# Key-tile sums and half of h_cols on GpSimd, with a rearranged start and end, in an attention and product-key MoE block

## The chip, the cores and the metric

One Trainium2 chip. The program runs on all eight cores, each with its own 1024 tokens of 128 numbers; nothing is exchanged. The time is the device time of the slowest core in microseconds (us).

## The reference

For each of eight sequences of 1024 tokens, with 128 channels, two heads of 64:

```python
x = x + _layernorm(attn(_layernorm(x)))      # attn: own layernorm with gain and bias, q, k, v,
                                             # q and k divided by their rms per head, softmax(q k^T) v, Wo, bo
x = x + _layernorm(ffn(_layernorm(x)))       # ffn on rows of 1024 = 32 x 32 numbers (8 tokens together)

def kmoe(x_flat, W_router, A, B, scale, bias, d_in1, d_in2, d_out1, d_out2, top_k):
    logits = x_flat @ W_router.T             # 64 experts
    vals, idx = jax.lax.top_k(logits, top_k) # the best two
    probs = jax.nn.softmax(vals, axis=-1)
    xs = x_flat.reshape(-1, d_in1, d_in2)
    Y = jnp.einsum('nkoi,nij,nkpj->nkop', A[idx], xs, B[idx])
    out = jnp.einsum('nkop,nk->nop', Y, probs).reshape(-1, d_out1 * d_out2)
    return out * scale + bias
```

`ffn` is `kmoe` from 32x32 to 64x64, a gelu, and `kmoe` back to 32x32. Everything is float32.

## The kernel before

A core works on eight tiles of 128 tokens (T = 8); TH = 4 tiles are a half. The order of all work is one list, PROGRAM (lines 72 to 92), of words `step.r.i`: step, half r, part i. Each engine goes through the list and executes what it has in each step, in that order, and waits on semaphores for what other engines deliver. So a step that waits holds up all that stands behind it on its engine. PSUM banks are dealt out in turn over the same list; the scores use two pairs of banks, one bank holds the values' sum (O_BANK), one the denominators' (DEN_BANK).

The steps around the change, in order:

- norm1 (VectorE): statistics and rsqrt by a chain of short operations (`rsqrt_begin`, `rsqrt_end`, lines 538 to 549). xnT (TensorE): transposes, copied by ScalarE.
- qkv.0.0 to .7 (line 825): one product of 384 columns per tile, each copied out of PSUM by ScalarE (L369). squares.0.0 to .3 (L394, ScalarE): squares of q and k of two tiles, from SBUF, summed by VectorE (L637). rms.0.i (L642, then the rsqrt chain) and parts.0.i (L650): q and k of four tiles are scaled in SBUF. kT, qT: transposed on TensorE (L832), split in a high half by ScalarE and a low half by VectorE (klT L657, qlT L659).
- keep: dummy products on TensorE (L810), two ahead of qkv.0.0 and one ahead of kT.0.0.
- scores.r.i (L844): for the query half r and key tile i, six products; ScalarE's exponential (L411) writes them to pT, which has four slots (SLOTS). The exponential of tile n waits until slot n - 4 has been read by values and den. values.r.i (L856): adds v times probabilities. den.r.i (L868), i = 0 to 3: adds the columns of two key tiles with a product by ones, for each head and tile of the pair in its own 32 rows.
- dcopy and ocopy (ScalarE) copy both sums. sel.r (L874): four products with a 128x2 matrix (den_pick) bring the denominators to token rows and add their two parts; VectorE inverts (L662). back.r (L881) spreads them, oT (L666, VectorE) multiplies, wo.r (L892) is the output product, in PSUM. norm_y.r and norm2.r (VectorE): two layer norms. xt.r and logits.r (TensorE) follow, then top2, route and the gathers of the feed-forward network.
- tables.0.0 to .6 (`split_tables`, VectorE): the down tables are split in two halves for the later gathers. tables.0.0 and .0.1 are a largest absolute value over 128x2048 (L521) of one table each, and wait for that table's two DMA copies (issued by SP, L345); .2 four short operations; .3 and .5 a scaling (L530); .4 and .6 the remainder, from two SBUF tiles (L534).
- center (VectorE) centers Wo and the bias; then GpSimd splits the biases in seven operations (L765 to L771), wanted by wo.0.
- x_bd.r.0 and .1: ScalarE and GpSimd place half of x each (L307 on GpSimd).
- gelu.r.i (ScalarE), then cols.r.i: gelu's output goes to h_cols in another layout, the lower half by ScalarE (L369), the upper by VectorE (L314), each two copies per step. dlogits.r (L964) needs all of it.
- end.1: VectorE turns the result (L734), takes statistics of four tiles (L554, L557), one rsqrt chain for all four, then normalises two tiles and adds x2, while ScalarE adds the offset to x2 of the other two, which VectorE finishes (L751). SP issues the stores of tiles 0 and 1 (two) and one of tiles 2 and 3, ScalarE the other.

GpSimd's work before: x_bd, the bias split, the sum of the first half's output.

Of the kernel before, what the change touches and what calls it, by code (L numbers as in the profile page):

```python
# [34 lines left out]
SLOTS = 4  # L35
FFN_LOADS = 4 * 16
# [35 lines left out]
for _word in """  # L72
norm1.0.0 norm1.0.1 xnT.0.0 norm1.1.0 keep.0.2 setup.0.0 norm1.1.1 qkv.0.0 qkv.0.1 squares.0.0 qkv.0.2 qkv.0.3 squares.0.1 xnT.0.1 qkv.0.4 rms.0.0
qkv.0.5 parts.0.0 squares.0.2 keep.0.1 kT.0.0 qT.0.0 tables.0.0 qkv.0.6 qkv.0.7 squares.0.3 scores.0.0 rms.0.1 scores.0.1 values.0.0 scores.0.2
scores.0.3 parts.0.1 values.0.1 values.0.2 tables.0.1 tables.0.2 kT.0.1 qT.0.1 den.0.0 den.0.1 center.0.0 scores.0.4 scores.0.5 tables.0.3 values.0.3
values.0.4 scores.0.6 scores.0.7 values.0.5 values.0.6 den.0.2 tables.0.4 den.0.3 tables.0.5 dcopy.0.0 scores.1.0 scores.1.1 tables.0.6 sel.0.0
values.0.7 ocopy.0.0 back.0.0 values.1.0 oT.0.0 wo.0.0 norm_y.0.0 norm_y.0.1 norm_y.0.2 scores.1.2 norm_y.0.3 norm2.0.0 den.1.0 scores.1.3 scores.1.4
norm2.0.1 values.1.1 values.1.2 values.1.3 norm2.0.2 norm2.0.3 values.1.4 den.1.1 scores.1.5 xt.0.0 scores.1.6 scores.1.7 logits.0.0 values.1.5
den.1.2 top2.0.0 prob.0.0 den.1.3 values.1.6 dcopy.1.0 x_bd.0.0 route.0.0 sel.1.0 gather_b.0.0 values.1.7 ocopy.1.0 gather_b.0.1 back.1.0 oT.1.0
gather_b.0.2 gather_b.0.3 wo.1.0 x_bd.0.1 stage1.0.0 norm_y.1.0 norm_y.1.1 slotp.0.0 norm_y.1.2 gather_a.0.0 gather_a.0.1 norm_y.1.3 turn_a.0.0  # L80
stage1.0.1 gather_a.0.2 turn_a.0.1 gather_a.0.3 turn_a.0.2 turn_a.0.3 stage1.0.2 stage1.0.3 stage2.0.0 norm2.1.0 stage2.0.1 gelu.0.0 norm2.1.1
norm2.1.2 cols.0.0 gelu.0.1 stage2.0.2 norm2.1.3 gelu.0.2 xt.1.0 cols.0.1 cols.0.2 logits.1.0 top2.1.0 stage2.0.3 gelu.0.3 prob.1.0 route.1.0 cols.0.3
gather_b.1.0 dlogits.0.0 gather_b.1.1 x_bd.1.0 dlogits.0.1 gather_b.1.2 slotp.1.0 x_bd.1.1 gather_b.1.3 gather_a.1.0 dlogits.0.2 dlogits.0.3
stage1.1.0 top2.0.1 gather_a.1.1 stage1.1.1 prob.0.1 stage1.1.2 turn_a.1.0 route.0.1 gather_a.1.2 gather_a.1.3 dgather_b.0.0 turn_a.1.1 turn_a.1.2
dgather_b.0.1 dgather_b.0.2 dgather_b.0.3 turn_a.1.3 stage2.1.0 spread.0.0 gelu.1.0 dstage1.0.0 cols.1.0 stage1.1.3 stage2.1.1 gelu.1.1 stage2.1.2
stage2.1.3 gelu.1.2 dgather_a.0.0 gelu.1.3 cols.1.1 cols.1.2 dgather_a.0.1 cols.1.3 dgather_a.0.2 dstage1.0.1 dstage1.0.2 dstage1.0.3 dlogits.1.0
dgather_a.0.3 dlogits.1.1 dlogits.1.2 dlogits.1.3 top2.1.1 dstage2.0.0 prob.1.1 dstage2.0.1 dstage2.0.2 route.1.1 dstage2.0.3 end.0.0 spread.1.0
dgather_b.1.0 dgather_a.1.0 end.0.1 dgather_b.1.1 dgather_a.1.1 dgather_b.1.2 dgather_b.1.3 dgather_a.1.2 dgather_a.1.3 dstage1.1.0 dstage1.1.1
dstage1.1.2 dstage1.1.3 dstage2.1.0 dstage2.1.1 end.0.2 dstage2.1.2 dstage2.1.3 end.0.3 end.0.4 end.1.0 end.1.1 end.1.2 end.1.3 end.1.4
""".split():  # L90
    _step, _r, _i = _word.split(".")
    PROGRAM.append((_step, int(_r), int(_i)))
# [69 lines left out]
def build_program(nc, x, w_qkv, w_o_bo, ln_affine, gammas, tables, w_up, w_down, bias_cols, scales, pick_consts, shape_consts, out):  # L162
    with ExitStack() as ctx:
# [116 lines left out]
        def emptied_counts(step, r, i):  # L280
# [3 lines left out]
            if step == "dstage2":  # L284
                return [(S["y_turned"], NTH[step, r, i])]
            if step == "dcopy":
                return [(S["den_copied"], NTH[step, r, i])]
# [781 lines left out]
```

## Time and profile before

| | us |
|---|---|
| median of 3 runs (144.79 to 146.74) | 146.08 |
| the profiled execution, its time | 145.59 |
| its span on the slowest core (core 6) | 143.7 |
| spans of the other cores | 140.6 to 141.9 |

Busy on core 6: TensorE 77% of the span, VectorE 72%, ScalarE 59%, GpSimd 16%. The granted TensorE clock is 0.970 to 0.983 on all cores and below 1.0 only after the last product. A busy share is an average over stages with different limits; the chain of waits tells which engine was waited for in each. Times in the rows are microseconds from the span's start; a row of a timeline has the start, the busy time, the engine, the line, what is written and read, and the number of merged instructions.

### The profile page before, as it was taken

To read this page: it belongs to the slowest core of one execution; us is meant where nothing else is said; L and a number is where in the kernel's file an instruction comes from. 1 tells how busy PE (TensorE), PEld (TensorE's weight loads), DVE (VectorE), ACT (ScalarE), POOL (GpSimd) and SP (SyncE) were. 2 spreads that over 40 slices of the span, in tenths; PEclk is the share of its full clock that TensorE was granted. 3 is DMA by queue.
4 is the path that set the end of the run, shared out by engine and by line. 5 is a ranking of instruction groups with operands and counts; after the bars stand their busy time and mean duration, and the time that the engine had idled before them with its cause. 6 is when DMAs were issued, how large, how long until landed. Compare 5 with 4: busy or idle time off the path is not lost.

```text
span 143.7 us, 4443 instructions; the slowest of 8 cores (140.6 to 143.7 us)
## 1 busy us (share of the span) xinstructions
PE 111.2 (77%) x1857; PEld 66.8 (47%) x1857; DVE 103.4 (72%) x331; ACT 84.8 (59%) x140; POOL 22.4 (16%) x29
## 2 busy tenths in 40 slices
PE   0059587999999999999799966997999776698100
PEld 0025342332245323345666744693869755596000
DVE  0588489999952794528999879888415995997680
ACT  0442869756654454996365999979666921663310
POOL 5000000004990000860000078000000000000300
PEclk9999999999999999999999999999999999999965
DMA  2999999400000000000000000000000000000033
GB/s 77 157 305 244 214 215 220 195 5 0 0 0 0 5 0 2 0 5 0 0 7 0 5 0 0 5 5 0 5 5 0 5 0 5 7 7 5 0 73 73
DMA packets 3011, 6.63 MB, mean 46 GB/s; under 512 B 816, under 2 KB 1840, under 8 KB 2608
## 3 DMA queue, kind: packets, MB, share of 16 engines
q1 hardware_dynamic: 2256, 5.77, 17.1%
q10 hardware_dynamic: 736, 0.59, 1.7%
q8 instruction: 14, 0.23, 0.7%
q14 instruction: 5, 0.04, 0.1%
HBM read 5.84 MB, written 0.52 MB: 44 GB/s over the span
## 4 chain that ended last, share of the span: by engine, by line
PE 60%; DVE 23%; issue 7%; ACT 5%; DMA 3%; DVEq 0%; ACTq 0%
PE psum L856 11%; PE psum L844 8%; PE psum L955 5%; PE psum L868 5%; PE psum L931 4%; PE psum L1001 3%; PE psum L1016 3%; DVE early L711 3%; PE psum L825 3%; DMA xin<-in_x 3%; PE psum L943 3%; DVE ydn L734 2%; DVE late L299 2%; DVE bn L554 2%; PE psum L964 2%
## 5 line engine op out<-in xcount | busy, mean ns | idle before, releaser
L411 ACT ACTIVATE pT<-psum,shift,exp_scale 128x1024 f32<-128x1024 f32 x16 | 18.5, 1202 | 11.7 <-PE psum L844 11.7
L856 PE MATMUL psum<-pT,early 128*64 128x512 f32 x64 | 15.9, 607 | 0.7 <-ACT pT L411 0.7
L307 POOL COPY x_bd<-xt 32x256 f32<-32x256 f32 x16 | 10.8, 672 | 35.4 <-ACT xt L369 34.8
L369 ACT ACTIVATE late<-psum 64x256 f32<-64x256 f32 (+1 forms) x24 | 10.3, 454 | 5.7 <-PE psum L1001 3.4
L369 ACT ACTIVATE x_bd<-xt 32x256 f32<-32x256 f32 x16 | 10.3, 645 | 0.2
L955 PE MATMUL psum<-early,tt 64*64 64x64 f32 x256 | 9.2, 221 | 1.2 <-DVE early L711 1.2
L931 PE MATMUL psum<-up_tab,hot_up 64*128 64x512 f32 x32 | 9.5, 637 | 0.4 <-issue 0.4
L955 PEld LDWEIGHTS psum<-early,tt 64*64 64x64 f32 x256 | 8.1, 135 | 3.1 <-DVE early L711 1.8
L943 PE MATMUL psum<-early,x_bd 64*64 64x64 f32 x256 | 8.6, 220 | 1.1 <-DVE early L705 1.0
L943 PEld LDWEIGHTS psum<-early,x_bd 64*64 64x64 f32 x256 | 8.0, 135 | 2.9 <-issue 2.1
L825 PE MATMUL psum<-wqkv,xnT 128*128 128x384 f32 x16 | 7.8, 631 | 1.6 <-ACT xnT L387 1.6
L705 DVE STREAM_TRANSPOSE early<-psum 128x512 f32<-128x512 f32 x8 | 7.9, 1055 | 1.5 <-PE psum L931 1.5
L724 DVE TENSOR_TENSOR late<-psum,prob_dn 128x512 f32<-128x512 f32 x8 | 5.3, 685 | 4.9 <-PE psum L991 4.7
L818 PE MATMUL psum<-cst,xn 128*128 128x128 f32 x8 | 1.7, 350 | 8.9 <-ACT xn L383 8.9
L1001 PE MATMUL psum<-late,gel 64*64 64x64 f32 x256 | 8.4, 219 | 0.1
L781 POOL TENSOR_TENSOR ydn<-x,ydn 128x512 f32<-128x512 f32 x1 | 1.3, 1261 | 45.0 <-ACT ydn L474 45.0
L711 DVE STREAM_TRANSPOSE early<-rows_a 128x512 f32<-128x512 f32 x8 | 8.0, 1058 | 0.4 <-ACT rows_a L461 0.4
L1001 PEld LDWEIGHTS psum<-late,gel 64*64 64x64 f32 x256 | 7.8, 135 | 0.4 <-issue 0.3
L868 PE MATMUL psum<-pT,ones 128*32 128x512 f32 x64 | 7.9, 600 | 0.0
L1016 PE MATMUL psum<-late 128*32 128x32 f32 x256 | 5.1, 197 | 3.6 <-issue 2.6
L299 DVE COPY late<-psum 64x256 f32<-64x256 f32 x16 | 6.8, 427 | 1.4 <-PE psum L1001 1.1
L468 ACT ACTIVATE gel<-psum 128x512 f32<-128x512 f32 x8 | 4.8, 596 | 4.5 <-PE psum L955 3.6
(153 smaller groups left out, 231.4 us busy)
## 6 DMA issues: line engine op xcount, KB each, us to landing
late<-in_a_down SPq DMA_DIRECT2D x2, 512.0 KB, 12.8
late<-in_b_down SPq DMA_DIRECT2D x2, 512.0 KB, 16.1
wdn<-in_w_down SPq DMA_DIRECT2D x1, 1024.0 KB, 18.7
up_tab<-in_a_up SPq DMA_DIRECT2D x1, 512.0 KB, 7.7
up_tab<-in_b_up SPq DMA_DIRECT2D x1, 512.0 KB, 10.5
xin<-in_x SPq DMA_DIRECT2D x3, 128.0 KB, 4.0
wup<-in_w_up SPq DMA_DIRECT2D x1, 256.0 KB, 16.1
out<-ydn SPq DMA_DIRECT2D x2, 128.0 KB, 2.4
```

Source lines behind the costliest of these rows:

```text
L307: last = copy(x_bd[to:to + G, :, D1 * k:D1 * k + D1].rearrange("j g (a t i) -> j i a t g", a=2, t=TH)[:, i4, :, :, :], src)
L369: return A.activation(dst, src, ACT.Copy)
L411: A.activation(pT[:, n % SLOTS, :, :].rearrange("p h q -> p (h q)"), bank_pair(step, r, i), ACT.Exp, bias=shift[:, 0:1], scale=exp_scale[: ...
L711: V.transpose(up_a[:, :, 16 * i:16 * i + 16].rearrange("q g o -> q o g"), rows_a[:, i % 2, :].rearrange("q (o i) -> q o i", i=D1))\
L825: close(M(begin(step, r, i)[:, 0:3 * C], xnT[:, i * P:(i + 1) * P], wqkv[:, :], start=True, stop=True))
L844: last = M(pair[:, BANK * h:BANK * h + BANK], k[half(h), keys], q[half(h), at], start=n == 0, stop=n == 2)
L856: last = M(bank_at(O_BANK)[half(h), :], vv[:, i, DH * h:DH * h + DH], pT[:, n % SLOTS, h, :], start=i == 0, stop=i == T - 1)
L868: last = M(bank_at(DEN_BANK)[to:to + D1, :], ones[:, :], pT[:, (n + odd) % SLOTS, h, :], start=i == 0, stop=i == TH - 1)
L931: close(M(ring_bank(step, r, i + up), hot_up[r][half(up), :, :, :].rearrange("e s k g -> e (s k g)"), up_tab[table][half(up), at:at + BANK ...
L943: last = M(bank[half(tau), F1 * p:F1 * p + F1], x_bd[half(tau), g, :], up_b[half(tau), g, :], start=True, stop=True)
L955: last = M(bank[half(tau), F1 * p:F1 * p + F1], tt[half(tau), g, :], up_a[half(tau), g, :], start=False, stop=p == CHUNK - 1)
L1001: last = M(bank[half(tau), HT * p:HT * p + HT], gel[r][half(tau), g, :], dn_b[half(tau), g, :, :], start=True, stop=True)
```

## The change

- q, k, v: qkv is replaced by qk.0.i (two tiles, 256 columns each, in one bank) and vv.0.i (v of four tiles in one bank). For the first half (qk.0.0, qk.0.1) q and k stay in PSUM banks 0 and 1: squares and parts read them there. qk.0.2 and .3 are copied out as before.
- Denominators: of the eight key tiles of each query half, tiles 0 to 2 and 3 to 5 are added by GpSimd (steps sum.r.0 to .3, 128x1024 each, into `sums`); den.r.0 multiplies the two sums by ones, den.r.1 tiles 6 and 7. The exponential waits for the addition that has read its slot. sel is four transposes; VectorE adds the four rows by a reduce, then inverts.
- cols: the upper half is placed by GpSimd instead of VectorE. dlogits waits for it.
- end.1: the rsqrt chain is made for tiles 0 and 1 and for 2 and 3, the two chains interleaved; ScalarE adds the offset to x2 of all four tiles, VectorE finishes each with one operation. SP and ScalarE issue two stores each.
- PROGRAM is another order: the keep steps are gone; tables.0.0 stands before kT.0.0, and tables.0.1 and .0.2 before rms.0.1 on VectorE; center before kT.0.1; tables.0.6 after norm2.0.3; later stages are reordered too.

```diff
 for _word in """
-norm1.0.0 norm1.0.1 xnT.0.0 norm1.1.0 keep.0.2 setup.0.0 norm1.1.1 qkv.0.0 qkv.0.1 squares.0.0 qkv.0.2 qkv.0.3 squares.0.1 xnT.0.1 qkv.0.4 rms.0.0
-qkv.0.5 parts.0.0 squares.0.2 keep.0.1 kT.0.0 qT.0.0 tables.0.0 qkv.0.6 qkv.0.7 squares.0.3 scores.0.0 rms.0.1 scores.0.1 values.0.0 scores.0.2
-scores.0.3 parts.0.1 values.0.1 values.0.2 tables.0.1 tables.0.2 kT.0.1 qT.0.1 den.0.0 den.0.1 center.0.0 scores.0.4 scores.0.5 tables.0.3 values.0.3
-values.0.4 scores.0.6 scores.0.7 values.0.5 values.0.6 den.0.2 tables.0.4 den.0.3 tables.0.5 dcopy.0.0 scores.1.0 scores.1.1 tables.0.6 sel.0.0
...
+norm1.0.0 norm1.0.1 norm1.1.0 xnT.0.0 setup.0.0 qk.0.0 squares.0.0 norm1.1.1 squares.0.1 qk.0.1 rms.0.0 parts.0.0 tables.0.0 vv.0.0 xnT.0.1 qk.0.2
+kT.0.0 qT.0.0 tables.0.1 squares.0.2 tables.0.2 qk.0.3 vv.0.1 scores.0.0 squares.0.3 rms.0.1 scores.0.1 sum.0.0 values.0.0 scores.0.2 parts.0.1
+scores.0.3 sum.0.1 center.0.0 values.0.1 values.0.2 kT.0.1 values.0.3 tables.0.3 qT.0.1 tables.0.4 scores.0.4 sum.0.2 scores.0.5 sum.0.3 scores.0.6
+values.0.4 values.0.5 scores.0.7 scores.1.0 values.0.6 values.0.7 den.0.0 tables.0.5 ocopy.0.0 den.0.1 dcopy.0.0 scores.1.1 sel.0.0 sum.1.0 values.1.0
+back.0.0 scores.1.2 oT.0.0 wo.0.0 scores.1.3 scores.1.4 values.1.1 norm_y.0.0 values.1.2 values.1.3 sum.1.1 norm_y.0.1 sum.1.2 scores.1.5 norm_y.0.2
+norm_y.0.3 scores.1.6 norm2.0.0 norm2.0.1 norm2.0.2 values.1.4 norm2.0.3 values.1.5 values.1.6 sum.1.3 xt.0.0 scores.1.7 logits.0.0 den.1.0 tables.0.6
+den.1.1 top2.0.0 route.0.0 prob.0.0 dcopy.1.0 x_bd.0.0 sel.1.0 gather_b.0.0 values.1.7 back.1.0 ocopy.1.0 gather_b.0.1 x_bd.0.1 oT.1.0 gather_b.0.2
...
@@ ScalarE
-                    A.activation(sq[:, :, ts, :], qkv[:, 0:2, ts, :], ACT.Square).then_inc(S["squares_ready"], 1)
+                    if i < 2:
+                        src = filled("qk", 0, i).rearrange("p (t m c) -> p t m c", t=2, m=2)
+                        A.activation(sq[:, :, ts, :].rearrange("p m t c -> p t m c"), src, ACT.Square).then_inc(S["squares_ready"], 1)
...
-                        act.wait_ge(S["den_filled"], NTH["den", before[0], before[1] // 2])
+                        if before[1] < SUMMED:
+                            act.wait_ge(S["sums_ready"], NTH["sum", before[0], SUM_OF[before[1]]])
+                        else:
+                            act.wait_ge(S["den_filled"], NTH["den", before[0], 1])
...
+                        for part in range(2):
+                            act.wait_ge(S["out_ready1"], TH // 2 * (part + 1))
+                            store(act, 1, 1, slice(TH // 2 * part, TH // 2 * part + TH // 2))
@@ VectorE
-                    emptied(V.reciprocal(rden[:, :, :], filled(step, r, i)[:, 0:TH * HEADS].rearrange("p (t h) -> p t h", h=HEADS)))
+                    turned = filled(step, r, i)[:, 0:BANK:D1].rearrange("p (t odd h) -> p t h odd", t=TH, odd=2)
+                    emptied(V.tensor_reduce(den_sum[:, :, :], turned, AX.X, ALU.add))
+                    dve.wait_ge(S["ring_by_D"], EMPTIED[step, r, i]["D"])
+                    V.reciprocal(rden[:, :, :], den_sum[:, :, :]).then_inc(S["rden_ready"], 1)
...
-                elif step == "cols":
-
-                    h_cols_free(dve, r)
-                    dve.wait_ge(S["ring_by_A"], EMPTIED["stage2", r, i]["A"])
-                    place_h(V.tensor_copy, r, i, 1).then_inc(S["h_cols_by_D"], 1)
@@ GpSimd
+                elif step == "sum":
+                    to, n = sums[:, i // 2, :, :], T * r + 3 * (i // 2)
+                    if r == 1 and i == 0:
+                        pool.wait_ge(S["den_filled"], NTH["den", 0, 0])
+                    pool.wait_ge(S["probs_ready"], n + 2 + i % 2)
+                    if i % 2 == 0:
+                        R.tensor_tensor(to, pT[:, n % SLOTS, :, :], pT[:, (n + 1) % SLOTS, :, :], ALU.add).then_inc(S["sums_ready"], 1)
+                    else:
+                        R.tensor_tensor(to, to, pT[:, (n + 2) % SLOTS, :, :], ALU.add).then_inc(S["sums_ready"], 1)
+                    pool.wait_ge(S["sums_ready"], NTH[step, r, i])
...
+                elif step == "cols":
+                    h_cols_free(pool, r)
+                    pool.wait_ge(S["ring_by_A"], EMPTIED["stage2", r, i]["A"])
+                    place_h(R.tensor_copy, r, i, 1).then_inc(S["h_cols_by_P"], 1)
+                    pool.wait_ge(S["h_cols_by_P"], NTH[step, r, i])
@@ TensorE
-                    close(M(begin(step, r, i)[:, 0:3 * C], xnT[:, i * P:(i + 1) * P], wqkv[:, :], start=True, stop=True))
+                    for t in range(2):
+                        at = P * (2 * i + t)
+                        last = M(bank[:, 2 * C * t:2 * C * t + 2 * C], xnT[:, at:at + P], wqkv[:, 0:2 * C], start=True, stop=True)
...
-                    pe.wait_ge(S["probs_ready"], n + 2)
+                    n = T * r + SUMMED
+                    if i == 0:
+                        pe.wait_ge(S["sums_ready"], TH * (r + 1))
+                    else:
+                        pe.wait_ge(S["probs_ready"], n + 2)
...
-                        last = M(bank[:, HEADS * t:HEADS * t + HEADS], den[:, P * t:P * t + P], den_pick[:, :], start=True, stop=True)
+                        last = nc.tensor.transpose(bank[:, P * t:P * t + P], den[:, P * t:P * t + P], ident)
```

## Rows read from the trace of the kernel before

**Rows 1.** Timeline of TensorE, the two wo steps: start us, busy us.

```profile
46.29 1.06 PE L892 MATMUL psum<-out_w,xnT 128*128 128x128 f32 x8
...
67.78 1.06 PE L892 MATMUL psum<-out_w,xnT 128*128 128x128 f32 x8
```

**Rows 2.** The page's groups: count, busy us, mean ns, idle before.

```profile
L411 ACT ACTIVATE pT<-psum,shift,exp_scale 128x1024 f32<-128x1024 f32 x16 | 18.5, 1202 | 11.7 <-PE psum L844 11.7
```

**Rows 3.** Chain of waits, 35 to 44 us: start us, us, what.

```profile
35.84 1.40 PE psum L844 x12
37.24 1.87 PE psum L856 x8
39.10 1.85 PE psum L868 x16
...
42.36 0.98 PE psum L874 x8
```

**Rows 4.** Timeline of VectorE, 13 to 29 us.

```profile
13.36 1.12 DVE L577 TENSOR_SCALAR xn<-xin,factor 128x128 f32<-128x128 f32 x4
...
17.02 0.69 DVE L637 TENSOR_REDUCE ssq<-early 128x8 f32<-128x512 f32 x1 [1.15 <-ACT early L394]
...
19.30 1.29 DVE L650 TENSOR_TENSOR early<-early,inv_rms 128x512 f32<-128x512 f32 x2
...
22.12 0.75 DVE L659 SCALAR_TENSOR_TENSOR qlT<-psum,gcol,qhT 128x512 f16<-128x512 f32 x1
22.79 2.28 DVE L521 TENSOR_REDUCE peak<-late 128x1 f32<-128x2048 f32 x1
...
27.37 1.29 DVE L650 TENSOR_TENSOR early<-early,inv_rms 128x512 f32<-128x512 f32 x2
```

**Rows 5.** Timeline of TensorE, the qkv products of tiles 0-3 and 4-5.

```profile
11.06 4.74 PE L825 MATMUL psum<-wqkv,xnT 128*128 128x384 f32 x8 [0.17 <-ACT xnT L387]
...
17.71 1.56 PE L825 MATMUL psum<-wqkv,xnT 128*128 128x384 f32 x4 [1.47 <-ACT xnT L387]
```

**Rows 6.** DMA issues of line 345: ns, issue times us, then time to landing.

```profile
L345 SPq DMA_DIRECT2D late<-in_a_down x2: 701/727/753, 5.2 to 6.0; - x2
DMA to landing us min/median/max: 11.3/12.8/14.4
...
L345 SPq DMA_DIRECT2D late<-in_b_down x1: 699/699/699, 7.3 to 7.3; - x1
DMA to landing us min/median/max: 17.8/17.8/17.8
```

**Rows 7.** Timeline of GpSimd, the addition of the first half's output.

```profile
134.25 1.26 POOL L781 TENSOR_TENSOR ydn<-x,ydn 128x512 f32<-128x512 f32 x1 [45.02 <-ACT ydn L474]
```

**Rows 8.** Timelines of VectorE and GpSimd, 37 to 42 us.

```profile
37.72 1.52 DVE L530 TENSOR_SCALAR tab<-late,tab_scale 128x2048 f16<-128x2048 f32 x1
39.28 2.35 DVE L534 SCALAR_TENSOR_TENSOR tab<-late,tab_scale,tab 64x2048 f16<-64x2048 f32 x1
...
39.53 2.19 POOL L768 COPY bias_hi<-bias_mid 64x64 bf16<-64x64 bf16 x1
```

**Rows 9.** Timelines of GpSimd and VectorE, one cast beside GpSimd, one alone.

```profile
85.48 0.61 POOL L307 COPY x_bd<-xt 32x256 f32<-32x256 f32 x1
...
85.53 0.59 DVE L596 CAST idx<-i 64x2 f32<-64x2 uint32 x1
...
94.60 0.16 DVE L596 CAST idx<-i 64x2 f32<-64x2 uint32 x1
```

**Rows 10.** Timeline of VectorE, first and last rows of norm_y.0 and norm2.0.

```profile
47.38 0.89 DVE L554 BATCH_NORM_STATS2 bn<-psum 128x6 f32<-128x128 f32 x4 [1.35 <-PE psum L892]
...
54.34 1.11 DVE L577 TENSOR_SCALAR xn<-x,factor 128x128 f32<-128x128 f32 x4
```

**Rows 11.** Chain of waits, the first of five such copies, 110 to 113 us.

```profile
110.39 0.38 DVE early L314
```

**Rows 12.** Timeline of SP's queue, the stores of the second half.

```profile
139.80 1.98 SPq L331 DMA_DIRECT2D out<-ydn  x3
```

## What I predict and why

> **What bounds the kernel now.** I read the page's chain of waits first, then its groups, then each engine's timeline, then the DMA views. TensorE leads the chain. It is full from the first scores to the second wo, which ends at 68.84 us; the first wo ends at 47.35 [rows 1]. In that stretch ScalarE's exponentials, 16 of 1.20 us, have room and wait 11.7 us for scores [rows 2]. The den products are pure TensorE work: two den steps take 1.85 on the chain, 0.93 each, and there are eight [rows 3]. Ahead of this stretch VectorE sets the pace: rms and parts follow each other without a gap, and the scores start when qlT is ready at 22.87 [rows 4]. GpSimd stands idle for most of the attention, except for the bias split. So work moved to it looks free. Whether it is depends on when it runs and on what VectorE reads at that moment.
>
> **First half of q and k.** Eight wide products become four pairs of 256 columns and two of v, so v no longer stands ahead of the squares. Four tiles of 384 columns took 4.74 us at the start and two took 1.56 later, so the start runs at the slower rate [rows 5]. Four tiles of 256 columns then take 3.2 and end at 14.2 rather than 15.8. The squares read PSUM at once, so a copy of 0.49 goes too. VectorE then is the limit: set-up ends at 13.3; squares.0.0 0.69, norm1.1.1 1.12 and squares.0.1 0.69 end at 15.9. rms, eight short operations of 0.2 from start to start, takes 1.6 (17.71 to 19.30), parts 1.29: parts.0.0 ends at 18.8, 1.8 earlier than the 20.6 of now [rows 4]. Two dummy products ahead of qkv and one later go; that they hold the rate up is not to be seen here, and I price them at nothing (up to 1.6 us if they did, the gain above).
>
> **The table reduces move in front of kT.0.0 and rms.0.1.** This is the part that takes that gain back. tables.0.0 now stands in VectorE's queue between parts.0.0 and klT. It waits for both copies of a_down. The second was issued at 6.0 and landed 14.4 later, at 20.3 [rows 6]. So VectorE stands still from 18.8 to 20.3, reduces until 22.6 (2.28), and klT and qlT (0.7 and 0.75) end at 24.1: the scores start 1.2 us later than now, in spite of the shorter front [rows 4]. tables.0.1 is next and waits for b_down, issued at 7.3 and landed 17.8 later, at 25.1 [rows 6]. It ends at 27.4; two squares (0.69 each) and the four short operations of tables.0.2 (0.8 together, by those of rms) end at 29.6, rms at 31.2, parts.0.1 at 32.6. Now it ends at 28.66 [rows 4]. In all that TensorE has scores 0 to 3 (0.70 each) and values 0 to 2 (0.93 each) to do and is through at 30.3 [rows 1, 3]; it then waits for kT.0.1 until the key half is scaled at 31.9. Center (1.1) comes before klT.1, so scores.0.4 starts at 34.4; now it starts at 32.46, with two den steps behind it.
>
> **The additions on GpSimd.** One 128x512 addition of two SBUF tiles took 1.26 us there [rows 7]; 128x1024 is then 2.5, and four of them per half are 10 us. Twelve of sixteen key tiles leave the den products: four den steps of 0.93 go, 3.7 us of TensorE. The Trainium skill (GPSIMD Engine Reference, Performance versus the Vector engine) has 4497 ns for a TensorTensor add of 2048 elements; an estimate from it is 2.2 for ours, and the sum would be 0.3 per addition better.
>
> Who is held by whom: a GpSimd copy of only 64x64 took 2.19 us while VectorE ran a two-tensor operation of 2.35 that had begun 0.25 earlier; it ended with it [rows 8]. The other way round, a VectorE cast of 64x2 that takes 0.16 alone took 0.59 when it began 0.05 into a GpSimd copy, and ended at 86.12, right after the copy's 86.09 [rows 9]. So one holds the other until its instruction is over. The Trainium skill (SBUF — State Buffer, Who interferes with whom) calls the shared port pair an exclusive lock, for VectorE operations with two SBUF inputs or in a two-port mode; the trace agrees, with these two numbers. This speaks against the change: rms and the rsqrt chains are made of such operations.
>
> In the first half the bias split on GpSimd needs center (33.7) and runs beside tables.0.3 and tables.0.4 (1.4 and 2.35), which end at 38.8 and hold it as now [rows 8]. sum.0.2 follows at 39.5 and ends at 42.0, sum.0.3 at 44.5. The exponential of tile 7 writes the slot of tile 3, so it waits for sum.0.2: its scores were ready at 39.5, it ends at 43.2, values.0.7 at 44.1. den.0.0 starts with sum.0.3's end at 44.5. Then, on TensorE in order: den 1.9, scores.1.1 0.7, sel by transposes 0.6, values.1.0 0.9, back 0.9, scores.1.2 0.7, wo 1.2: the first wo ends at 51.4 instead of 47.35. From there to the second wo is 21.5 us now [rows 1]; two den steps (1.9), sel (0.98, to some 0.6 with half the records) and scores.1.2 (0.7) less make it 18.5: 69.9 instead of 68.84, **+1.1 us**. The reduce and reciprocal behind sel (0.25 and 0.2) hide under values.1.0.
>
> Where VectorE is held: rms.0.1 runs from 29.7 to 31.2. sum.0.0 can begin when exponential 1 is over, at 27.9, and ends at 30.5; sum.0.1 follows to 33.1. No row shows an addition against a chain. Bounds: nothing (VectorE slips in first each time) and two whole additions, 5.0. By the row nearest, the held cast, an operation begun within the other's waits to its end: 0.4 plus one more addition, **+2.9**. TensorE is waiting for parts.0.1 there, so all of it is lost. In the second half VectorE's norm_y.0 and norm2.0 take 8.1 us, 47.38 to 55.45 [rows 10], with two chains of some 1.4 each; four additions fall beside them. Bounds 0 and 5.0, I take one addition, **+2.5**: xt.0 stands in TensorE's queue just where norm2.0 would end unheld (8.4 us of scores and values against 8.1), so there is no cover.
>
> **The upper part of h_cols on GpSimd.** Sixteen VectorE copies of 0.38 to 0.69 go. Five of 0.38 lie on the chain between 109.99 and 113.1 (one shown) [rows 11]: 2.0 us at least, 6.8 at most, if all were on it. A GpSimd copy of half as many partitions and the same length took 0.61 [rows 9], so two take 1.3, as ScalarE's own half does: hidden behind it. I take **-3.0**.
>
> **End.** Instead of nine short operations on four tiles there are eighteen on pairs, interleaved so that their waits hide each other: start to start 0.2 now. The last tile is done about when it is now. What goes is a store: SP issues three of these one after the other, 0.66 each, up to 141.78, and ScalarE one [rows 12]. With two on each queue SP's last is issued one earlier: **-0.7** (0 to -1.3).
>
> **Sum.** 145.59 + 1.1 - 3.0 - 0.7 = 143.0 without VectorE being held by the additions; + 2.9 + 2.5 = 148.4. The profiled execution lies 0.49 below the median of 146.08, so 148.9.
>
> **Rivals.** (a) VectorE hardly waits: its short operations get in between additions. For it: additions are not back to back after the first two. Against: the held cast. 143.5 (141 to 145.5); with a cheaper h_cols it is over 2% faster. It decides for faster from a hold under 1 us in all and h_cols worth 3.3 or more. (b) The holds are real but fall where TensorE has work, half of each: 146.2, no change. (c) The loads land sooner than in this trace or the shorter den work governs alone: -3.7 den, -0.8 sel, -1.8 front, -3.0 and -0.7: about 136 at best, 140 with the sums' own waits. Against: 20.3 and 25.1 are landings, and nothing in the DMA order changes [rows 6]. (d) The additions are held in turn by VectorE and each half loses two whole ones: 151 to 153.
>
> **Numbers.** Forecast (148.9, own range 146.5 to 151) 0.40; (a) 0.27; (b) 0.15; (c) 0.06; (d) 0.12. Range 140.5 to 152.5. Faster by over 2% (below 143.2): half of (a), all of (c) and the forecast's other small misses, 0.23. Slower by over 2% (above 149.0): half of the forecast, (d) and a part that the later reordering may add, 0.42; the rest 0.35. Two per cent is about what a measurement of this kernel can tell from no change.
>
> **What would show it.** tables.0.0 (the reduce) should start at a DMA's landing, with VectorE idle before it by 1 to 2 us, and the first scores at about 24 us; if they start by 23, the load step is wrong. kT.0.1 on TensorE should come at 32 to 35 with an idle stretch before it. Short VectorE operations of 0.17 should appear with 1 to 2.5 us in rms.0.1 and in norm_y.0 or norm2.0, ending with an addition; if all stay below 0.3, (a) is right. Additions should take 2.5; at 1.3 the whole middle is wrong. Exponential 7 should wait for GpSimd. The chain late in the kernel should no longer have the copies of line 314, and the last store should be issued by 141 less the shift.

## The result, and the profile after

The kernel after takes 1.045 times as long as the kernel before (95% interval 1.032 to 1.059): 152.7 us in the profiled execution against 145.7 us, the median of before in the same comparison. Executions in which the cores of one die ran at a visibly lower clock are left out of every comparison here; e1, e9 and e10 had one undisturbed execution or none, so for them I use the spans of undisturbed cores. In the two profiled executions the median core has a span of 141.5 us before and 150.0 after.

The page of the kernel after, slowest core (core 0): busy times, granted clock, the chain's shares, two groups of GpSimd.

```profile
PE 110.8 (73%) x1830; PEld 69.5 (46%) x1830; DVE 105.7 (70%) x324; ACT 83.6 (55%) x138; POOL 48.6 (32%) x53
...
PEclk9999998697589999997799999999999999999975
...
PE 35%; DVE 27%; DMA 12%; ACT 10%; issue 5%; SPq 5%; POOL 4%; ACTq 0%; DVEq 0%; POOLq 0%
...
L857 POOL TENSOR_TENSOR late<-pT 128x1024 f32<-128x1024 f32 x4 | 10.4, 2590 | 32.4 <-ACT pT L428 32.4
...
L859 POOL TENSOR_TENSOR late<-late,pT 128x1024 f32<-128x1024 f32 x4 | 10.3, 2574 | 1.8 <-ACT pT L428 1.7
```

No engine is busier in share than before except GpSimd, and yet the time went up: the loss is waits. The row of the granted clock has dips (86, 758, 77) that the kernel before never showed ahead of the last product. Where they fall is read from TensorE's timeline, rows that answer to [rows 1] and to the starts named in the prediction.

```profile
24.80 0.39 PE L949 MATMUL psum<-qhT,khT 64*128 64x512 f16 x2 [2.93 <-DVE qlT L693]
...
36.84 1.12 PE L937 MATMUL psum<-cst,early 128*128 128x128 f32 x4 [4.58 <-DVE early L684]
...
56.61 1.10 PE L1001 MATMUL psum<-out_w,xnT 128*128 128x128 f32 x8
...
69.23 0.66 PE L1009 MATMUL psum<-cst,xn 128*128 128x128 f32 x4 [3.08 <-DVE xn L607]
...
80.33 1.05 PE L1001 MATMUL psum<-out_w,xnT 128*128 128x128 f32 x8
```

TensorE stands still three times, 2.93, 4.58 and 3.08 us, each time for VectorE. The granted clock over these stretches (start:end, length, busy, clock, DMA):

```profile
24.00:26.00 2.00, 1.20 (x10) 0.89 0.90 353
26.00:29.00 3.00, 2.85 (x11) 0.51 0.10 39
36.00:42.00 6.00, 5.16 (x18) 0.50 0.01 3
...
70.00:73.00 3.00, 3.00 (x26) 0.50 0.01 3
```

Each idle stretch is followed by one at 0.50, the lower of the engine's two levels (1.2 GHz). What VectorE did meanwhile:

```profile
20.88 2.29 DVE L538 TENSOR_REDUCE peak<-late 128x1 f32<-128x2048 f32 x1 [1.54 <-DMA late<-in_a_down]
...
25.76 2.29 DVE L538 TENSOR_REDUCE peak<-late 128x1 f32<-128x2048 f32 x1 [1.21 <-DMA late<-in_b_down]
...
28.69 2.33 DVE L540 TENSOR_SCALAR peak<-peak 128x2 f32<-128x2 f32 x1
31.05 0.17 DVE L541 TENSOR_SCALAR bits<-peak 128x2 int32<-128x2 int32 x1
31.25 2.27 DVE L542 TENSOR_SCALAR unscale<-bits 128x2 f32<-128x2 f32 x1
...
36.10 1.29 DVE L684 TENSOR_TENSOR early<-early,inv_rms 128x512 f32<-128x512 f32 x2
...
42.51 2.35 DVE L551 SCALAR_TENSOR_TENSOR tab<-late,tab_scale,tab 64x2048 f16<-64x2048 f32 x1
44.90 3.27 DVE L547 TENSOR_SCALAR tab<-late,tab_scale 128x2048 f16<-128x2048 f32 x1
...
59.09 1.22 DVE L594 TENSOR_SCALAR rv<-mv 128x4 f32<-128x4 f32 x1
...
61.09 2.32 DVE L566 SCALAR_TENSOR_TENSOR rb<-rt 128x4 f32<-128x4 f32 x1
```

And GpSimd:

```profile
28.64 2.35 POOL L857 TENSOR_TENSOR late<-pT 128x1024 f32<-128x1024 f32 x1 [26.10 <-ACT pT L428]
31.14 2.35 POOL L859 TENSOR_TENSOR late<-late,pT 128x1024 f32<-128x1024 f32 x1 [0.16 <-ACT pT L428]
...
43.78 3.30 POOL L857 TENSOR_TENSOR late<-pT 128x1024 f32<-128x1024 f32 x1 [1.20 <-ACT pT L428]
47.16 3.23 POOL L859 TENSOR_TENSOR late<-late,pT 128x1024 f32<-128x1024 f32 x1
```

Operations of 128x2 elements, 0.17 us in the same chain when free, take 2.33 and 2.27 and end with an addition: 28.64 + 2.35 = 30.99 against 28.69 + 2.33 = 31.02; 33.49 against 33.52. One operation is held per addition, then VectorE goes on until the next addition. In the second half L594 and L566 are held (1.22 and 2.32). The other way round, VectorE's scaling of a table (L547) and the two additions 43.78 and 47.16 lengthen each other: 3.27, 3.30 and 3.23 us, where L547 takes 1.28 (core 3) and an addition 2.35 alone. The ends tell how: L551 at 44.86, the addition at 47.08, L547 at 48.17, the next addition at 50.39, that is 2.22, 1.09 and 2.22 us apart. I read this as taking turns: each waits until the other's whole instruction is over and then runs at about its own length. The chain of waits from 8 to 62 us strings these together, five of its pieces being held operations or lengthened additions:

```profile
8.25 17.49 DMA late<-in_b_down
...
28.77 2.26 DVE peak L540
...
31.25 2.28 DVE unscale L542
...
43.78 3.31 POOL late L857
...
47.16 3.24 POOL late L859
...
50.53 1.92 PE psum L977 x16
...
61.18 2.25 DVE rb L566
```

Over all eight cores (median of each; the parts of one core add up, the medians nearly):

| | before | after | change | predicted |
|---|---|---|---|---|
| first wo ends | 46.5 | 56.1 | +9.6 | +7.0 |
| first to second wo | 21.5 | 24.0 | +2.5 | -0.5 |
| second wo to the end of the span | 73.7 | 69.5 | -4.2 | -3.7 |

The predicted column is the prediction's own: 51.4 - 47.35 + 2.9; 18.5 - 21.5 + 2.5; -3.0 - 0.7.

One core of the same execution is a control. On core 7 b_down had landed before VectorE came to it (no idle ahead of the reduce at 22.02); there the first wo ends at 53.4, the second at 76.1, the span at 145.7. VectorE and GpSimd of core 7:

```profile
26.47 1.92 DVE L672 TENSOR_SCALAR rv<-ssq 128x16 f32<-128x16 f32 x1
28.49 2.31 DVE L559 TENSOR_SCALAR rs<-rv 128x16 int32<-128x16 int32 x1
30.84 0.17 DVE L561 SCALAR_TENSOR_TENSOR rt<-rs 128x16 f32<-128x16 f32 x1
```

```profile
26.00 2.35 POOL L857 TENSOR_TENSOR late<-pT 128x1024 f32<-128x1024 f32 x1 [23.46 <-ACT pT L428]
28.43 2.34 POOL L859 TENSOR_TENSOR late<-late,pT 128x1024 f32<-128x1024 f32 x1
```

The holds are there too, on rms.0.1 itself. Core 1, where VectorE waits 0.35 us for b_down, is nearly like it: 53.9, 77.6 and 147.1. So ahead of the first wo the later loads go with 2.7 us on the median core and 4.3 on core 0. On core 7 TensorE's clock stays at 1.00 in 66 to 72 us, and the two wo lie 22.7 apart; the 1.3 us from there to the 24.0 of the median are the clock, which e5 bears out.

### The profile page after: what moved, and what is told of

It is laid out like the page before. It is cut to its first block, busy times and chain, and to the rows that moved or that the text cites. A ratio compares the mean times of both kernels' runs of the same rounds, so it can differ in the third digit from the quotient of the medians.

```text
span 150.9 us, 4430 instructions; the slowest of 8 cores (145.7 to 150.9 us)
## 1 busy us (share of the span) xinstructions
PE 110.8 (73%) x1830; PEld 69.5 (46%) x1830; DVE 105.7 (70%) x324; ACT 83.6 (55%) x138; POOL 48.6 (32%) x53
## 4 chain that ended last, share of the span: by engine, by line
PE 35%; DVE 27%; DMA 12%; ACT 10%; issue 5%; SPq 5%; POOL 4%; ACTq 0%; DVEq 0%; POOLq 0%
DMA late<-in_b_down 12%; DVE early L748 4%; PE psum L1064 4%; ACT late L377 4%; PE psum L1125 3%; PE psum L977 3%; PE psum L949 3%; PE psum L1110 3%; DVE early L742 3%; PE psum L1052 3%; PE psum L961 3%; ACT early L377 3%; PE psum L1040 2%; POOL late L857 2%; POOL late L859 2%
## 5 line engine op out<-in xcount | busy, mean ns | idle before, releaser
L857 POOL TENSOR_TENSOR late<-pT 128x1024 f32<-128x1024 f32 x4 | 10.4, 2590 | 32.4 <-ACT pT L428 32.4
L961 PE MATMUL psum<-pT,early 128*64 128x512 f32 x64 | 17.7, 667 | 0.2 <-ACT pT L428 0.2
L377 ACT ACTIVATE late<-psum 64x256 f32<-64x256 f32 (+1 forms) x24 | 10.4, 452 | 4.5 <-PE psum L1110 2.9
L322 POOL COPY late<-gel 64x256 f32<-64x256 f32 x8 | 5.0, 630 | 18.4 <-ACT gel L485 18.2
L859 POOL TENSOR_TENSOR late<-late,pT 128x1024 f32<-128x1024 f32 x4 | 10.3, 2574 | 1.8 <-ACT pT L428 1.7
L949 PE MATMUL psum<-qhT,khT 64*128 64x512 f16 x32 | 7.0, 432 | 3.5 <-DVE qlT L693 2.9
L1040 PE MATMUL psum<-up_tab,hot_up 64*128 64x512 f32 x32 | 8.8, 626 | 0.4 <-issue 0.4
L322 POOL COPY early<-gel 64x256 f32<-64x256 f32 x8 | 5.0, 625 | 12.7 <-PE psum L1052 7.3
L961 PEld LDWEIGHTS psum<-pT,early 128*64 128x64 f32 x64 | 3.9, 144 | 8.8 <-issue 5.8
```

Of the source, the lines that this page charges most:

```text
L377: return A.activation(dst, src, ACT.Copy)
L857: R.tensor_tensor(to, pT[:, n % SLOTS, :, :], pT[:, (n + 1) % SLOTS, :, :], ALU.add).then_inc(S["sums_ready"], 1)
L859: R.tensor_tensor(to, to, pT[:, (n + 2) % SLOTS, :, :], ALU.add).then_inc(S["sums_ready"], 1)
L949: last = M(pair[:, BANK * h:BANK * h + BANK], k[half(h), keys], q[half(h), at], start=n == 0, stop=n == 2)
L961: last = M(bank_at(O_BANK)[half(h), :], vv[:, i, DH * h:DH * h + DH], pT[:, n % SLOTS, h, :], start=i == 0, stop=i == T - 1)
L1040: close(M(ring_bank(step, r, i + up), hot_up[r][half(up), :, :, :].rearrange("e s k g -> e (s k g)"), up_tab[table][half(up), at:at + BANK ...
```

## The experiments

Twelve kernels. For orientation, from the profiled execution of each: median over the cores of the end of the first and second wo and of the span; and the time of the slowest core, median of the executions (for e1 the medians are over cores 0, 1 and 4 to 7, and no time can be given). Of PROGRAM the edits list only the words that changed.

| kernel | 1st wo | 2nd wo | span | time |
|---|---|---|---|---|
| before | 46.5 | 68.0 | 141.5 | 145.1 |
| after | 56.1 | 80.5 | 150.0 | 152.4 |
| e1 old table order | 57.2 | 81.4 | 150.9 | |
| e2 no additions | 50.3 | 71.9 | 142.5 | 146.2 |
| e3 both | 48.2 | 69.9 | 140.5 | 142.7 |
| e4 thin additions | 49.0 | 68.6 | 138.2 | 143.2 |
| e5 dummy products | 57.6 | 80.2 | 150.8 | 155.8 |
| e6 e3, h_cols on VectorE | 48.1 | 69.8 | 145.6 | 149.2 |
| e7 e3, old end | 48.1 | 69.8 | 141.1 | 143.3 |
| e8 e3, additions in 2nd half | 48.2 | 71.9 | 142.0 | 144.8 |
| e9 e1, bias split last | 54.1 | 77.6 | 147.1 | 150.7 |
| e10 e3, additions in 1st half | 55.8 | 77.5 | 147.6 | 150.4 |
| e11 before, h_cols on GpSimd | 46.6 | 68.1 | 140.2 | 142.7 |
| e12 e11 with the new end | 46.1 | 67.6 | 139.2 | 141.9 |

**e1: the old table order.** In PROGRAM of after:

```diff
-parts.0.0 tables.0.0 vv.0.0 xnT.0.1 qk.0.2 kT.0.0 qT.0.0 tables.0.1 squares.0.2 tables.0.2
+parts.0.0 vv.0.0 xnT.0.1 qk.0.2 kT.0.0 qT.0.0 tables.0.0 squares.0.2
...
+parts.0.1 tables.0.1 tables.0.2
```

> The changed kernel with only three words of PROGRAM moved: tables.0.0 behind qT.0.0, tables.0.1 and tables.0.2 behind parts.0.1, as VectorE had them before. Everything else of the change stays. Theory O (the order: VectorE waits for the two table loads at 19.3 and 24.6 us and then reduces ahead of work that TensorE needs) expects most of the loss back: about 146 us, first scores at 21 to 22 us, no idle stretch of TensorE before kT.0.1. Theory H (GpSimd's additions hold VectorE's two-tensor and two-port operations for up to a whole addition of 2.35 us) expects the additions now to fall on rms.0.1 instead of tables.0.2, so that only the load waits come back, some 3 us: about 149.

Cores 0, 1 and 4 to 7 had spans of 150.2 to 151.5 us, no less than in after. On core 0 the scores start at 21.3 instead of 24.8 and kT.0.1 at 31.2 instead of 36.8, and by the first wo all but 0.7 us of that is lost again; by the medians the first wo even comes 1.1 later. GpSimd's timeline shows it:

```profile
38.65 2.18 POOL L845 COPY bias_hi<-bias_mid 64x64 bf16<-64x64 bf16 x1
40.89 1.33 POOL L846 COPY bias_hi<-bias_mid 32x160 bf16<-32x160 bf16 x1
...
43.24 2.34 POOL L857 TENSOR_TENSOR late<-pT 128x1024 f32<-128x1024 f32 x1
```

The third addition runs without a gap behind the bias split, which VectorE's table passes hold until 43.2. e9 takes this up.

**e2: the denominators back on TensorE**, table order as in after.

```diff
-sum.0.0 sum.0.1 sum.0.2 sum.0.3 den.0.0 den.0.1 sum.1.0 sum.1.1 sum.1.2 sum.1.3 den.1.0 den.1.1
+den.0.0 den.0.1 den.0.2 den.0.3 den.1.0 den.1.1 den.1.2 den.1.3
...
-                            added = pT[:, (n + odd) % SLOTS, h, :] if i else sums[:, odd, h, :]
+                            added = pT[:, (n + odd) % SLOTS, h, :]
```

> The changed kernel with the denominators as before: GpSimd adds no key tiles, four den steps per half stand in TensorE's list again. The new order of the table reduces stays. Theory H expects VectorE's short operations to take 0.2 us again where they took 2.33, 2.27, 1.22 and 2.32, so kT.0.1 comes 4 us earlier and norm2.0 ends 3 us earlier, against 3.7 us more of TensorE products: about 147. Theory O expects that the waits for the loads stay and TensorE has 3.7 us more to do: about 153, no better than the changed kernel.

146.2 us, 1.005 (1.002 to 1.008) of before: 6 us better than after. No short operation of VectorE takes over 0.2 us any more.

**e3: both**, e1's edit and e2's edit together.

> Both together: table reduces where they were and denominators as before; what stays of the change is q and k of the first half in PSUM, den by transposes, the upper half of h_cols on GpSimd, the end in tile pairs and the later order. If order and holds make up the whole loss (both theories), this is faster than the kernel before: 141 to 143. If it is above 146, a third part of the change costs too.

142.7 us, 0.983 (0.979 to 0.987): faster than both kernels. So the table order costs 3.5 us of the slowest core's time where there are no additions (e2 against e3), and 2.0 of the median span, as the core whose loads land last sets the time. Where there are additions it costs nothing by the median span (150.0 in after, 150.9 in e1). The prices don't add: in e1 TensorE waits 3.06 us for tile 7's exponential, which waits for the third addition, so what the order gives is spent there.

**e4: the additions at 32 of 512 columns.** As in after but for `[..., 0:32]` in both additions; the sums' other columns are filled with ones at the start, so the denominators of those queries are left out.

```diff
-R.tensor_tensor(to, pT[:, n % SLOTS, :, :], pT[:, (n + 1) % SLOTS, :, :], ALU.add)
+R.tensor_tensor(to[:, :, 0:32], pT[:, n % SLOTS, :, 0:32], pT[:, (n + 1) % SLOTS, :, 0:32], ALU.add)
```

> The changed kernel with additions of 2 x 32 columns instead of 2 x 512, so that the denominators of the other queries are left out (filled with ones). Same semaphores, same order, same number of GpSimd instructions. Theory H expects each to hold VectorE for 0.2 us at most, tables.0.2's operations at 0.2, den.0.0 not waiting for GpSimd: about 144 to 146. If the cost lay in the waits that the additions bring (queues behind them) and not in their length, the time stays near 152.

But for that fill, all steps, waits and TensorE work are those of after; only an addition's length is another.

```profile
26.22 0.32 POOL L858 TENSOR_TENSOR late<-pT 128x64 f32<-128x64 f32 x1 [21.94 <-ACT pT L428]
```

From 2.35 to 0.32 us per addition, and the time goes from 152.4 to 143.2 (0.988 of before, 0.981 to 0.995). The longest short operation is 0.33. So about 9 us are the length of eight additions, not the added semaphores nor the new order. From the first to the second wo e4 takes 19.5 us on every core, e3 21.7: what TensorE gains by fewer den products is 2.1 us there, in sight only when the additions are nearly free.

**e5: dummy products in TensorE's idle stretches of after** (12, 18 and 12), to keep the granted clock up.

```diff
+keep.0.12 scores.0.0
...
+keep.0.18 kT.0.1
...
+keep.1.12 xt.0.0
```

> The changed kernel with dummy products on TensorE (128x512 in half precision, into the denominators' bank while nothing is kept there) in its three idle stretches: 12 ahead of scores.0.0, 18 ahead of kT.0.1, 12 ahead of xt.0.0. In the profile of the changed kernel the granted clock falls to 0.5 after each of these stretches (25 to 29, 36 to 43, 70 to 74 us). If the slow level is a term of the loss beside the holds, it should give back 3 to 5 us: 147.5 to 149.5. If the slow level is hidden behind the wait for GpSimd's additions (exponential 7 waits for sum.0.2), it gives back 1 to 2 us: 150.5.

Neither came: 155.8 us, 1.072 (1.066 to 1.078), slower still. On core 0 the products of kT.0.1 take 0.66 instead of 1.12 and start at 34.6, 2.3 us earlier, but

```profile
47.19 1.98 PE L961 MATMUL psum<-pT,early 128*64 128x512 f32 x4 [3.07 <-ACT pT L428]
```

the values of tile 7 wait for an exponential that waits for the third addition, which here too stands behind the bias split (43.51). The split itself takes 7.1 us (36.32 to 43.43) where it took 4.0 in after (38.60 to 42.58), as more of it falls beside the table passes. A faster TensorE in the first half only waits longer. That clock is a consequence of the idle stretches; it is not what after can win back first. The dummies did not come in the way of kT.0.1: on core 0 they end at 34.55, as the key half is scaled. On core 4 (kT.0.1 at 38.5) TensorE still waits 0.46 us for VectorE behind them; there the first table landed late, and its reduce starts only at 22.63, after 3.35 us of waiting.

Between the two wo it is otherwise:

```profile
57.06 1.11 PE L1001 MATMUL psum<-out_w,xnT 128*128 128x128 f32 x8
79.78 1.06 PE L1001 MATMUL psum<-out_w,xnT 128*128 128x128 f32 x8
```

All eight cores take 22.7 us from one to the other, with the clock at 1.00, where after takes 22.7 on core 7 and 23.7 to 25.0 on the rest. So the lower clock costs 1.3 us of the median there, and the dummies give it back. What they lose is ahead of it (first wo 1.5 later) and behind it (1.0 more from the second wo to the end, not followed further). By the median span e5 is 0.8 behind after; the larger part of the 3.4 us in the time is spread between the cores (core 4 has 153.6).

**e6: e3 with the upper h_cols back on VectorE**, at the places of the new list.

```diff
-                    place_h(R.tensor_copy, r, i, 1).then_inc(S["h_cols_by_P"], 1)
+                    place_h(V.tensor_copy, r, i, 1).then_inc(S["h_cols_by_P"], 1)
```

> Of e3_both, only the upper part of h_cols goes back to VectorE. The prediction put GpSimd's doing it at 3.0 us (between 2.0 and 6.8): 145.7. If ScalarE's own half, 1.3 us per step, is what dlogits waits for anyway, the gain is smaller: 143 to 144.

149.2 us, 1.027 (1.019 to 1.035): 6.5 more than e3, just under my upper bound of 6.8. By the median span it is 5.1. On core 0 the first dlogits starts at 95.2 us instead of 91.5, the second at 119.1 instead of 113.9. What is ahead of the second, VectorE and then TensorE:

```profile
115.75 2.48 DVE L757 TENSOR_TENSOR late<-psum,prob_dn 128x512 f32<-128x512 f32 x4
118.27 0.77 DVE L322 COPY early<-gel 64x256 f32<-64x256 f32 x2
```

```profile
119.14 3.68 PE L1066 MATMUL psum<-wdn,early 128*64 128x64 f32 x64 [3.37 <-issue]
```

The last pair of copies stands behind other work of VectorE; TensorE waits 3.4 us for it and then runs dlogits with the clock at 0.50 (119 to 123 us), 3.68 us where e3 has 2.08; core 3 has the same wait and yet 2.08. In e3 GpSimd made this pair at 110.44.

**e7: e3 with the end as before**, one chain for four tiles and three stores on SP.

```diff
-end.1.1 end.1.4
+end.1.1 end.1.2 end.1.3 end.1.4
```

> Of e3_both, only the end of the second half goes back to one chain for four tiles and to three stores from SP. The prediction put the pairs at 0.7 us (0 to 1.3): 143.4. If the second chain's operations cost as much as the stores give, 142.7 as e3_both.

143.3 against 142.7 us: the end is worth 0.7, as priced.

**e8: e3 with additions in the second half only.**

```diff
-den.1.0 den.1.1 den.1.2 den.1.3
+sum.1.0 sum.1.1 sum.1.2 sum.1.3 den.1.0 den.1.1
```

> e3_both with GpSimd's additions in the second half alone (steps sum.1.0 to .3, two den steps less on TensorE, 1.9 us). In the changed kernel these four additions held two operations of norm_y.0, 1.22 and 2.32 us instead of 0.17, so norm2.0 ended 3.2 us late. Theory H (a held chain that TensorE waits for costs its whole length): 142.7 + 3.2 - 1.9 + up to 2 for a fall of TensorE's level: 144 to 146. If the holds matter only ahead of the first half's scores, it gains 1 to 2 us: 141.

144.8 us, 2.2 more than e3. VectorE, in norm_y.0, and GpSimd:

```profile
49.37 1.22 DVE L594 TENSOR_SCALAR rv<-mv 128x4 f32<-128x4 f32 x1
...
51.37 2.32 DVE L566 SCALAR_TENSOR_TENSOR rb<-rt 128x4 f32<-128x4 f32 x1
```

```profile
48.20 2.36 POOL L857 TENSOR_TENSOR late<-late,pT 128x1024 f32<-128x1024 f32 x1 [0.90 <-ACT pT L428]
51.32 2.36 POOL L855 TENSOR_TENSOR late<-pT 128x1024 f32<-128x1024 f32 x1 [0.76 <-ACT pT L428]
54.35 2.36 POOL L857 TENSOR_TENSOR late<-late,pT 128x1024 f32<-128x1024 f32 x1 [0.67 <-ACT pT L428]
```

Two of these three hold a chain operation, 1.05 and 2.15 us over its 0.17. The third, at 54.35, holds nothing: VectorE then reads PSUM with L716 (54.12, 1.13) and takes statistics. Between the two wo e8 takes 2.0 us more than e3: 3.2 of holds, less the 2.1 of den work saved, and 0.9 for the lower clock behind a wait of 3.08 us at xt.0.

**e9: e1 with GpSimd's bias split behind the fourth addition.**

```diff
-sum.0.3
+sum.0.3 split.0.0
...
-                if step == "center":
+                if step == "split":
```

> The kernel after with the table steps of VectorE at their old places, and GpSimd's seven bias operations behind the four additions of the first half instead of between them. Theory: with the tables back, what bounds the first half is GpSimd's queue: the bias operations took 36.06 to 43.2 us there (2.2 us each while VectorE's table passes ran, 0.4 alone) and stood ahead of the additions for which exponential 7 and the denominators wait. Without them in front, the third addition should start near 37 to 38 us instead of 43.24, the first product with w_o should end near 51 to 53 us instead of 57.0, and the undisturbed cores should come to 145 to 148 us (kernel before 145.7): most of the loss given back with no addition taken away. Rival: the additions themselves, through the operations of VectorE that they hold and TensorE's lower clock after its idle stretch, are the price; then the first w_o product still ends at 55 us or later and the time stays at 150 to 152 us.

Spans of 146.5 to 148.8 us, median 147.1, against 150.9 of e1, and the first wo at 54.0 and 54.6 on cores 0 and 4. The place of the split is worth 3.8 us; the spans are where the queue theory put them, the wo lies later than its 51 to 53, just under the rival's 55, and the third addition starts at 39.62, not at 37 to 38. What is left stands in GpSimd's and TensorE's rows:

```profile
39.62 3.46 POOL L857 TENSOR_TENSOR late<-pT 128x1024 f32<-128x1024 f32 x1 [9.55 <-ACT pT L428]
```

```profile
36.69 0.61 PE L949 MATMUL psum<-qhT,khT 64*128 64x512 f16 x2 [2.06 <-DVE klT L691]
```

The addition starts when exponential 4 is over and is stretched by the table passes; the scores before it run at the lower clock (0.61 where 0.39 is usual), after two held operations of rms.0.1 (2.23 and 2.32) had kept TensorE idle. I read from this that three things stand nearly level in the first half: the held chain with the clock behind it, the bias split, and the additions' own length.

**e10: e3 with additions in the first half only.**

```diff
-den.0.0 den.0.1 den.0.2 den.0.3
+sum.0.0 sum.0.1 sum.0.2 sum.0.3 den.0.0 den.0.1
```

> The table order of before, the additions on GpSimd in the first half only; the second half's denominators are all summed by TensorE as before. With no additions at all this order took 142.7 us, with those of the second half 144.8. Theory: the two halves' prices add up and the first half's is the rest, so first w_o product at 56 to 57 us and 147 to 150 us in all. Rival: TensorE's relief (eight products of 512 columns fewer per half) is only worth something in the second half, or the price of the first half is partly absorbed behind it: then below 146 us.

Spans of 146.9 to 148.6 us, median 147.6 against 140.5 of e3: 7.1 for the first half, where e8 has 1.5 by the same measure. Together 8.6; e1, which has both, is 10.4 above e3.

**e11: the kernel before, with the upper h_cols on GpSimd.** GpSimd also waits for the end of each of its copies to x_bd and h_cols, as in after; nothing else is changed.

```diff
-                    place_h(V.tensor_copy, r, i, 1).then_inc(S["h_cols_by_D"], 1)
+                    place_h(R.tensor_copy, r, i, 1).then_inc(S["h_cols_by_D"], 1)
```

> The kernel before with one edit: the upper part of h_cols placed by GpSimd at the same places of the list instead of by VectorE. Theory: VectorE is rid of eight steps in the last 60 us, which the prediction priced at 3.0 us (bounds 2.0 and 6.8): 142 to 143.7 us. Rival: in this list the VectorE copies stand where VectorE waits anyway, and the 7.0 us that the reverse edit cost in the other list was the price of that list; then 145 us or more.

142.7 us, 0.983 (0.978 to 0.988): 2.5 us. That is the whole gain of e7's kernel (143.3), which has the rest of the new list, q and k in PSUM and sel by transposes besides. These give nothing measurable. The 7.0 us of the expectation is 6.5 by the figures given with e6.

**e12: e11 with the new end** of the kernel after, pairs of tiles and two stores on each queue.

```diff
-end.1.1 end.1.2 end.1.3 end.1.4
+end.1.1 end.1.4
```

> The kernel before with the two edits that paid, and nothing else: the upper part of h_cols on GpSimd at the old places of the list (alone 142.65 us, ratio 0.983) and the end in tile pairs (0.7 us in the other list). Theory: the two lie one behind the other, so they add: 141.7 to 142.3 us, ratio 0.975 to 0.980, not behind the version with the whole new list (142.7), which would say that PSUM for q and k and the new order give nothing. Rival: the pairs' gain hangs on the new list; then 142.5 us or more.

141.9 us, 0.978 (0.974 to 0.983), the fastest of all, with two of the parts alone. The gains add: 2.5 and 0.7.

## Why the prediction was right or wrong

I forecast 148.9 (own range 146.5 to 151); it is 152.4. The direction came, but the time grew by 6.6 us and not by 2.8. That the value lies in the wide range at all, 0.1 us from its end, is luck: its number is that of rival (d). By the table above, 2.6 us were missed ahead of the first wo and 3.0 between the two. Of the 2.6, 0.9 is that my sum started from the slowest core of before (first wo at 47.35, median 46.5). Step by step:

- **Front and loads.** Held in kind: the scores start at 23.7 in the median against 24.1, and VectorE is idle for both loads on five cores, for one on two, for none on core 7. I had the move eating only the front's own gain. Without additions it costs 3.5 us of the time (e2 against e3), with them nothing (e1), while the cores of one execution lie up to 4.3 us apart at the first wo as their loads land. TensorE took kT.0.1 at 35.2 in the median, against 34.8 with my hold.
- **What is held.** Right in kind, and e4 shows that it is the additions' length. I set +2.9 in the first half: "0.4 plus one more addition", by a copy that stood alone. The pair of additions held one operation each: 2.16 and 2.10 over 0.17 on core 0 (of tables.0.2, with rms.0.1 free), 1.75 and 2.14 on core 7 (of rms.0.1, as named). The term is 4.3 or 3.9, inside its bounds.
- **The first half's middle failed.** With my hold, sum.0.3 would end and den.0.0 start at 47.4; den.0.0 starts at 48.9 in the median, and TensorE waits 0.9 us there for the last addition. I let sum.0.2 and sum.0.3 take 2.5 each. The table passes that hold the bias split [rows 8] also hold additions: 3.3 and 3.2 on core 0, the last ending at 50.4. I had the row and used it for the split alone. Behind kT.0.1 TensorE also ran at 0.50 for six microseconds, which no term of the sum had. The two do not simply add: core 3, whose clock fell later and for a shorter time (kT.0.1 still took 0.66), had its split held until 44.64, its exponential of tile 7 waited 3.62 us for the third addition, and its first wo ends at 56.8 all the same.
- **Second half.** Holds 2.5, measured 3.2 (1.05 and 2.15). Relief 3.0: of this the den steps' 1.9 came, as 2.1 (e4 against e3); the 1.1 for sel and scores.1.2 did not, as e3, which has both, takes 21.65 us where before takes 21.5. The clock, at nothing in the sum, costs 1.3 behind the wait of 3.08 us at xt.0 (e5, core 7). So 21.5 + 3.2 - 2.0 + 1.3 is the 24.0 measured, and 0.7, 1.0 and 1.3 are the 3.0 missed. That xt.0 has no cover was right.
- **h_cols.** -3.0; measured -2.5 in the old list (e11). In the new list the reverse edit costs 6.5, as VectorE's copies come late there and TensorE waits and slows: the price belongs to the place, not to the copy.
- **End.** -0.7; measured -0.7 (e7, e12).
- **At nothing.** Dummies gone, q and k in PSUM, sel by transposes, the reordered rest: e7 against e11 bears them out together (+0.7, if anything), not one by one. So the 1.8 us of a shorter front never came into the open.
- **Rivals.** (a) falls with the 2.3 us operations, (b) with the uncovered waits, (c) with the landings. (d) had the number and, for the first half, the reason: two whole additions. The second half lost one and a half and the clock.

The Trainium skill (SBUF — State Buffer, Who interferes with whom) calls the port pair shared by VectorE and GpSimd an exclusive lock; the trace agrees, with the common ends at 30.99 and 31.02 and the turns behind 43.78. The estimate of 2.2 us per addition from the Trainium skill (GPSIMD Engine Reference, Performance versus the Vector engine) compares with 2.35 measured.

What stays open: how much of the first half's loss each of its three limits would give back alone, why sel and scores.1.2 gave no relief, and why on core 7 the clock stayed at 1.00 behind the same wait at xt.0.

## What to carry to other kernels

An idle GpSimd is no free adder: each elementwise operation that it runs on SBUF can hold one small operation of VectorE for its whole length, so ask not how busy GpSimd is but what chain VectorE has in that window. Put such work where VectorE reads PSUM or takes statistics. Here eight additions of 2.35 us cost 9 us more than eight of 0.32 (which did less; the same work in more, shorter pieces was not run). And take a many-part change apart before judging it: two of its parts are worth 3.2 us (e12); with the rest added, after is 10.5 us slower than with these two alone. Compare all cores, too: one whose loads land late sets the time and can look like a cost of the code.

## What the runs showed that I had not expected

The hold is mutual: L547 took 3.27 instead of 1.28 us and the additions beside it 3.2 to 4.0 instead of 2.35 over the cores of after, each in its turn behind the other. A chain of eight short operations beside one addition loses one hold, not several: behind L540 held 2.33 the next, L541, took 0.17. After idle stretches of TensorE of 2.9, 4.6 and 3.1 us on core 0 the clock was at 0.50 for about 3, 6 and 3 us, and four transposes took 1.12 instead of 0.66 us. A wait of 3 us so costs more than 3: in e6 1.6 us of core 0 are dlogits at the lower level. And the core whose loads landed early has a span 4.3 us under the median of the same execution, 2.7 of it ahead of the first wo.
